# Writing out TensorE's loops in two stages of a decoder layer while the other engines keep theirs

## What was changed

On TensorE alone, the loop over the batch rows of the linear stage and the loop over the group pairs of the softmax stage become loops of the program that builds the kernel: their bodies are emitted 4 and 6 times, one behind another, with constants in place of the loop's register. Every other engine keeps its loops. The order of TensorE's instructions stays the same.

```diff
@@ linear attention stage, TensorE @@
-            with pe.Fori(0, B) as b:
+            for b in range(0, B):
 
                 pe.wait_ge(x_loaded, b * 16 + 16)
                 for t in range(NT):
...
@@ softmax attention stage @@
-        def groups(eng, first_maxima, body):
+        def groups(eng, first_maxima, body, unrolled=False):
             first_maxima()
             body(0, 0, True)
             body(1, 1, True)
-            with eng.Fori(1, G // 2 - 1) as i:
-                body(2 * i, 0, True)
-                body(2 * i + 1, 1, True)
+            if unrolled:
+                for i in range(1, G // 2 - 1):
+                    body(2 * i, 0, True)
+                    body(2 * i + 1, 1, True)
+            else:
+                with eng.Fori(1, G // 2 - 1) as i:
+                    body(2 * i, 0, True)
+                    body(2 * i + 1, 1, True)
             body(G - 2, 0, True)
             body(G - 1, 1, False)
             body(G, 0, False, late=True)
...
@@ softmax attention stage, TensorE @@
-            groups(pe, first, body)
+            groups(pe, first, body, unrolled=True)
```

## What the kernel has to compute

```python
def attn(x):                     # linear attention, B=4, N=1024, D=512
    q = softmax(x @ Wq, axis=-1); k = softmax(x @ Wk, axis=-2); v = x @ Wv
    ctx = einsum('bnd,bne->bde', k, v) * scale
    return (einsum('bnd,bde->bne', q, ctx) / 512) @ Wo

def xattn(x, ctx):               # 16 heads of 32
    y = softmax(mask(q(x) @ k(x).T) * scale) @ v(x)            # causal
    y = y + softmax(qc(x) @ kc(ctx).T * scale) @ vc(ctx)       # 1601 keys
    return y @ Wp

def ffn(x):                      # 8 experts, top 1
    probs = softmax(x @ router_w); e = argmax(probs)
    return max(probs) * (x @ expert_w[e])

x = layernorm(x + attn(x))
x = layernorm(x + xattn(x, ctx))
x = layernorm(x + ffn(x))
```

## The kernel as it stood

| what | value |
|---|---|
| time, median of 3 runs | 3274.42 us (3270.33 to 3275.54) |
| the profiled execution | 3273.68 us, span 3272.1 us |
| TensorE matmul busy | 3047.0 us (93%), 18302 instructions |
| TensorE weight load busy | 1297.0 us (40%) |
| VectorE busy | 2077.8 us (64%) |
| ScalarE busy | 1689.0 us (52%) |
| GpSimd busy | 1886.1 us (58%) |
| mean granted TensorE clock | 0.964 |

### One profiled run, no edit

How to read it: one execution, slowest core, us unless ns; L and a number is a source line. 1 busy time by engine, 2 the same in 40 slices (tenths; PEclk the granted TensorE clock), 3 DMA queues, 4 the chain that set the end, 5 groups by cost and what they waited for, 6 DMA issues and landing times. The chain is left out here.

```text
span 3272.1 us, 60525 instructions
## 1 busy us (share of the span) xinstructions
PE 3047.0 (93%) x18302; PEld 1297.0 (40%) x18302; DVE 2077.8 (64%) x4131; ACT 1689.0 (52%) x3271; POOL 1886.1 (58%) x839
## 2 busy tenths in 40 slices
PE   6998998998998999999999999999999999968877
PEld 3444454444452333333333333333333333313344
DVE  5444344344345877777777777777777777707766
ACT  4232132132130566666666666676666666644545
POOL 3010010010002698888888888897897988874657
PEclk8999999999997999999999999999999999988989
DMA  5033033033037375466556547545654754537454
GB/s 197 4 140 113 1 140 115 1 142 114 1 137 187 69 156 116 101 140 127 107 115 147 118 100 150 126 95 124 140 111 99 155 119 99 114 76 256 171 154 131
DMA packets 202476, 385.18 MB, mean 118 GB/s; under 512 B 39230, under 2 KB 115952, under 8 KB 186163
## 3 DMA queue, kind: packets, MB, share of 16 engines
q1 hardware_dynamic: 174818, 227.15, 24.4%
q0 software_dynamic: 26768, 152.95, 21.5%
q10 hardware_dynamic: 576, 1.05, 0.1%
HBM read 166.57 MB, written 98.36 MB: 81 GB/s over the span
## 5 line engine op out<-in xcount | busy, mean ns | idle before, releaser
L975 POOL TENSOR_TENSOR pool_sum<-pool_sum,prob 128x2048 f32<-128x2048 f32 (+2 forms) x352 | 1430.1, 4063 | 206.3 <-ACT prob L1153 188.5
L1181 DVE TENSOR_REDUCE part_cross<-ps_max 128x1 f32<-128x400 f32 (+1 forms) x2048 | 1013.9, 563 | 288.4 <-PE ps_max L1029 285.4
L1153 ACT ACTIVATE prob<-ps_score 128x512 f32<-128x512 f32 (+4 forms) x1984 | 955.3, 571 | 411.5 <-PE ps_score L1044 317.7
L1029 PE MATMUL ps_max<-ks,qs 96*128 96x400 f16 (+5 forms) x2816 | 895.7, 340 | 19.7 <-DMA qs<-qc_scratch 16.3
L1044 PE MATMUL ps_score<-qs,ks 97*128 97x512 f16 (+4 forms) x2432 | 866.4, 367 | 36.0 <-issue 26.2
L1029 PEld LDWEIGHTS ps_max<-ks,qs 96*128 96x128 f16 x2816 | 274.6, 98 | 555.4 <-DVE part_cross L1181 288.3
L1181 DVE TENSOR_REDUCE part_self<-ps_max 128x1 f32<-128x512 f32 (+3 forms) x768 | 375.1, 546 | 117.1 <-PE ps_max L1029 80.9
L1063 PE MATMUL ps_y<-prob,vs 128*32 128x512 f32 (+4 forms) x3968 | 445.7, 563 | 0.0
L1044 PEld LDWEIGHTS ps_score<-qs,ks 97*128 97x128 f16 (+1 forms) x2432 | 239.5, 99 | 279.7 <-ACT prob L1153 99.6
L606 DVE SCALAR_TENSOR_TENSOR strips<-ps,b_heads,strips 128x512 f16<-128x512 f32 (+1 forms) x160 | 110.2, 702 | 198.4 <-ACT strips L512 198.3
L309 POOL TENSOR_TENSOR rstd<-var_eps,minus_half 128x8 f32<-128x8 f32 x4 | 6.7, 1667 | 386.8 <-DVE var_eps L592 386.8
(11 more groups left out here) (262 smaller groups left out, 4296.1 us busy)
## 6 DMA issues: line engine op xcount, KB each, us to landing
dma_sum<-prob POOLq DMA_DIRECT2D x112, 1024.0 KB, 7.8
ks<-kc_scratch SPq DMA_DIRECT2D x51, 400.2 KB, 8.5
rec<-rec_scratch SPq DMA_DIRECT2D x256, 64.0 KB, 2.1
qs<-qc_scratch SPq DMA_DIRECT2D x102, 128.0 KB, 8.4
vs<-vc_scratch SPq DMA_DIRECT2D x17, 768.0 KB
kc_scratch<-strips SPq DMA_DIRECT2D x32, 400.2 KB, 3.2
vc_scratch<-v_out SPq DMA_DIRECT2D x48, 256.0 KB, 2.3
qs<-q_scratch SPq DMA_DIRECT2D x96, 128.0 KB, 4.9
```

The source lines that it names most:

```text
L975: pool.tensor_tensor(total[0:k, :, f:BANK], total[0:k, :, f:BANK], home(s)[0:k, :, f:BANK], ALU.add)\
L1029: last = pe.matmul(bank[:, 0:n_k], qs[a][p][0:HL, c, h, t * P:(t + 1) * P], ks[a][p][0:HL, h, k0:k0 + n_k], start=True, stop=True)
L1153: act.activation(home(s)[0:k, h, f:BANK], ps_score[0:k, n % SCORES, f:BANK], ACT.Exp, scale=SCALE / WEIGHT ** 2).then_inc(prob_ready, 1)
L1181: dve.tensor_reduce(part[a][:, u, i:i + 1], bank[:, 0:n_k], AX.X, ALU.max).then_inc(max_done, 1)
```

## Measured

Faster: a run takes 0.62% less time than it did.

The changed kernel takes 3252.94 us (median; 3250.4 to 3258.83) against 3274.98 us before: ratio 0.9938, 95% interval 0.9923 to 0.9954, so it is faster by 0.6%. (The ratios compare the means of the runs, so they differ a little from the quotient of two medians: by the means the change gives 20.4 us, by the medians 22.0.) The profiled execution took 3258.83 us, 6 us above that median.

The account below looks back on a forecast made before the run. TensorE was taken to bound both stages. Keeping 16 of 35 us (softmax) and 10 of 13 (linear) gave 3274 - 26 = 3248 us, keeping all 48 gave 3226; leaning to the first, it predicted 3244 us, range 3224 to 3260.

Parts of the forecast that it names:

- The pauses were taken for jumps that wait for code: TensorE, both stages: 5 pauses at the scores and 3 at the first transposes, 26.2 and 15.0 us, are jumps awaiting code.
- The most that a softmax pass could give: Softmax stage: a jump costs 7.1 us, pause and slow matmuls behind it; 5 x 7.1 = 35 us at most.
- ScalarE's and VectorE's jumps, out of sight before: Other engines still jump, hidden under TensorE's pause; if about 4.4 us each, TensorE runs ahead about 3 us, then waits.
- The linear stage was to keep 10 of 13 us: Linear stage, TensorE's jumps: 4.5 us each, 13 us in all, of which an estimated 10 us are kept.
- The softmax stage was to keep 16 of 35 us: Softmax stage: TensorE runs ahead by three score banks and four maxima, about 3 us, then waits; 16 us kept of 35.
- the case that did happen, long jumps on the other engines too: ScalarE's and VectorE's jumps also take about 4.4 us: 26 us kept, 3274 - 26 = 3248 us; the case leaned to.
- the case of short jumps: ScalarE's and VectorE's jumps are short, so all 48 us of both stages are kept: 3226 us.
- Slower by straight code that arrives late: Written-out streams pause twice a pass: 20 pauses of 5.3 us against 8, 3274 + 64 = 3338 us; slower given 0.03.

## Afterwards

### Why the prediction was right in its bounds and too high in its gain

The main cause. The change is faster because TensorE, which bounds both stages, no longer waits for code when it jumps back to the start of a long loop: 8 pauses of 4.7 to 5.4 us, 41.2 us in all, are gone from its waits. It keeps only 22.0 us (3274.98 to 3252.94). In the softmax stage ScalarE and VectorE jump back at the same places, and TensorE, with its few banks full, waits 2.2 to 2.5 us for them at each of the five starts; and behind that shorter wait more of its work falls into half clock, 41.9 us against 22.4. With the loops of those two written out as well the kernel took 3223.55 us, 49.5 us below the kernel before; with theirs written out and TensorE's kept it took 3271.15 us, no measurable gain. So the engines' pauses lie side by side, and TensorE's, the longest, hides the rest.

Point by point:

- The pauses were taken for jumps that wait for code. Right: with a jump of a few instructions put at each of the same 8 places the changed kernel took 3254.62 us, as without them, and the written-out kernel fetched 33 packets of code fewer.
- The most that a softmax pass could give was put at 7.1 us per jump, 48 us with the linear stage, 3226 us. Right within 4 us a stage: with all three engines written out the softmax stage took 1800.3 us, 38.4 less than before, where 35 were named, and the linear stage 1031.0 us, 15.4 less, where 13 were named.
- ScalarE's and VectorE's jumps, out of sight before, were assumed at 4.4 us each. With the change they were 3.6 to 3.9 us and 3.0 to 3.3 us. This took part of the gain away, as was leaned to.
- The linear stage was to keep 10 of 13 us; it kept 11.2. The transposes start 0.8 us behind the work before them, when VectorE's last output is done, and the product behind them waits 1.4 to 1.9 us for VectorE's low parts. The prediction gave no reason for the 3 us that it took off, so that the nearness is in part luck: with VectorE's loop written out too the product still waited 1.1 to 1.2 us, so that most of this wait is not VectorE's jump.
- The softmax stage was to keep 16 of 35 us, by about 3 us for each of five jumps in which TensorE runs ahead on its banks; it kept 9.2 (12 in the trace with the softmax loop alone written out). This is the term that was mis-sized, twice over. TensorE ran ahead for only 2.2 us before it stopped. And the 7.1 us per jump hold a pause and the slow matmuls behind it, of which only the pause shrank: TensorE's idle time in the stage fell by 17.0 us, but its busy time for the same instructions rose by 7.8 us. The half clock, which began inside the pauses before, now falls on work, and three of its five stretches are longer, 10.2 us against 6.8. That all of the 7.8 us are low clock is not shown.
- The likeliest time of 3244 us was thus 9 us low, inside the range of 3224 to 3260; the sum for the case that did happen, long jumps on the other engines too, had said 3248. It was blended with the case of short jumps and 3226 us, which the trace before could neither show nor exclude.
- Slower by straight code that arrives late: this did not happen; no "issue" is left among the waits of TensorE's matmuls.

Neither of the two other engines alone explains the loss. With ScalarE's softmax loop written out beside TensorE's the kernel took 3255.2 us, nothing gained, for TensorE then waited 16.6 us for VectorE; with VectorE's in its place 3243.96 us, 9 us less than with the change, while TensorE's wait for ScalarE stayed at 12.0 us; with both the softmax stage fell by 29 us. The profile puts a wait down to the engine that let go last, and the one behind it stays unseen until the first is gone.

The Trainium skill, in "TensorE: Matmul & The Clock Gate", section "HAM oscillation — how this bites in real kernels", describes work that starts at the low clock after each wait. The trace before agrees: 0.50 of full clock behind the pause of 5.3 us. After, it agrees only in part: the first wait, of 2.25 us, passes at full clock, and the clock falls 0.4 us after work has begun again, to 0.52 in the 7 us behind.

### What to carry to other kernels

A pause at the top of a loop whose releaser is "issue" was here the price of a long jump back, and writing the loop out on the engine that bounds the time took it away. A small loop put in the same place tells the jump from its distance. But look at what the other engines do in the same microseconds: if each has a jump there, writing out one engine gives a part (22 us here), the others alone nothing (2 us within the noise), and all three together the whole (49.5 us). Do not subtract a pause and the slow work behind it as one: here the pause fell to half, and the work at half clock nearly doubled.

### What the runs showed of the hardware

- A far jump back cost TensorE 4.7 to 5.4 us of standing still in the kernel before (at the three linear places about 0.8 us of it was a needed wait), ScalarE 3.5 to 4.2 us and VectorE 3.0 to 3.3 us; one of a few instructions cost TensorE at most 0.8 us.
- Waits of 2.2 to 2.5 us were followed by 6.75 to 10.25 us at half clock, with 5.9 to 10.1 us of work in it; behind the pauses of 5.1 to 5.4 us it was 3.4 to 6.1 us of work. With VectorE's softmax loop written out too, waits of 2.1 to 2.8 us were followed by only 3.5 to 6.75 us at half clock; why is open.
- Three engines that jump at once hardly slow each other: with two of the three written out TensorE's pause fell from 5.2 to 4.8 us in the mean.
